# A one-core attention and expert layer: the written orders of all five engines and the products' banks replaced by a second set

## The diff under test

Nothing outside the five order strings differs: the same tasks, the same instructions, the same waits by data. The strings are written anew. Two lines of each side stand for the tables here (`...` marks what is left out); the first is of `PE_ORDER`, the second of `ACT_ORDER`.

```diff
-rt.0@01 rt.1@23 xt.0@01 qk.0.0.0@01 qk.0.0.1@23 su.0@01 su.1@45 gt.0.0.1@6 vm.0@01 su.2@23 qk.0.1.0@45 gt.0.0.2@6
...
-ex.3.0.3.3.1 Ac.3.1 Yc.3.0.3 Sd.3.0.2 Sd.3.0.3 Sd.3.0.1 Sd.3.0.0 yl.3.0 ye.3.0 Ac.3.0
...
+rt.0@01 rt.1@23 xt.0@45 su.1@23 gt.0.0.3@6 qk.0.0.0@45 qk.0.0.1@23 su.0@45 gt.0.0.1@1 su.2@56 qk.0.1.0@23 up.0.0.1@6
...
+Ac.3.1 Sd.3.0.2 yl.3.0 ye.3.0 Sd.3.0.3 Ac.3.0
```

More of the change, by code:

```diff
@@ new lines @@
+sc.1.1.0.0.1@56 mx.1.1.51@01 pv.1.0.3.3 ct.1.0.3@4 sc.1.1.0.1.0@23 mx.1.1.52@56 sc.1.1.0.1.1@01 pv.1.1.0.0
+mx.1.1.53@23 sc.1.1.0.2.0@01 sc.1.1.0.2.1@45 pv.1.1.0.1 sc.1.1.0.3.0@01 mx.2.0.0@23 sc.1.1.0.3.1@45 pv.1.1.0.2
+sc.1.1.0.4.0@01 mx.2.0.1@23 sc.1.1.0.4.1@45 pv.1.1.0.3 mx.2.0.2@01 sc.1.1.0.5.0@23 sc.1.1.0.5.1@56 pv.1.1.0.4
+sc.1.1.0.6.0@01 mx.2.0.3@23 sc.1.1.0.6.1@45 pv.1.1.0.5 sc.1.1.0.7.1@45 sc.1.1.0.7.0@23 mx.2.1.0@01 mt.1.1.1@6
+sc.1.1.1.0.0@45 pv.1.1.0.6 pv.1.1.0.7 mx.2.1.1@01 sc.1.1.1.0.1@23 sc.1.1.1.1.0@45 ct.1.0.1@6 mx.2.1.2@01
@@ new lines @@
+sc.1.1.1.1.1@23 ct.1.0.0@6 sc.1.1.1.2.0@45 ct.1.0.2@1 sc.1.1.1.2.1@23 pv.1.1.1.0 pv.1.1.1.1 sc.1.1.1.3.0@45
+mx.2.1.3@01 sc.1.1.1.3.1@23 sm.1.7@6 sc.1.1.1.4.1@45 mx.2.1.4@01 sc.1.1.1.4.0@23 pv.1.1.1.2 sc.1.1.1.5.1@45
+mx.2.1.5@01 sc.1.1.1.5.0@23 pv.1.1.1.3 pv.1.1.1.4 mx.2.1.6@45 sc.1.1.1.6.1@23 sc.1.1.1.6.0@01 pv.1.1.1.5 mx.2.1.7@23
+sc.1.1.1.7.0@45 sc.1.1.2.0.0@01 sm.2.0@6 sc.1.1.1.7.1@45 sc.1.1.2.0.1@23 pv.1.1.1.6 pv.1.1.1.7 mx.2.1.8@01
+sc.1.1.2.1.0@45 ac.1.0.0@6 ac.1.0.1 mx.2.1.9@23 sc.1.1.2.2.0@45 sc.1.1.2.1.1@01 pv.1.1.2.0 sc.1.1.2.3.0@23
@@ new lines @@
+mx.2.1.10@45 ac.1.0.2 sc.1.1.2.2.1@01 mx.2.1.11@23 sc.1.1.2.3.1@45 pv.1.1.2.1 pv.1.1.2.2 sc.1.1.2.4.1@01
+sc.1.1.2.4.0@23 mx.2.1.12@45 ac.1.0.3 gt.1.1.2@0 gt.1.1.1@2 gt.1.1.0@3 up.1.1.2@1 gt.1.1.3@5 up.1.1.0@4 up.1.1.1@0
+pv.1.1.2.3 pv.1.1.2.4 sc.1.1.2.5.0@45 sc.1.1.2.5.1@23 sc.1.1.2.6.1@01 ac.1.0.4 up.1.1.3@5 sc.1.1.2.6.0@23
+sc.1.1.2.7.1@01 pv.1.1.2.5 mx.2.0.4@01 sc.1.1.2.7.0@45 sc.1.1.3.0.1@23 pv.1.1.2.6 pv.1.1.2.7 mx.2.1.13@45
+sc.1.1.3.0.0@01 ac.1.0.5 mx.2.0.5@23 sc.1.1.3.1.0@45 ac.1.0.6 sc.1.1.3.2.0@23 mx.2.0.6@01 mx.2.0.7@45 ac.1.0.7
```

577 lines of the change are left out of this document (281 added, 296 removed).

## The computation

```python
xn = layernorm(x)                                  # over the last axis, no weights
# attention: 16 heads of 8, rope on Q and K, causal
qkv = xn @ Wqkv
scores = einsum('bhqd,bhkd->bhqk', rope(Q), rope(K)) / sqrt(8)
attn = softmax(where(causal, scores, lowest), axis=-1)
y = einsum('bhqk,bhkd->bhqd', attn, V).reshape(B, T, C) @ Wproj
# feed-forward: a gated MLP of 512 ...
mlp = silu(xn @ Wg + bg) * (xn @ Wu + bu) @ Wd + bd
# ... and 4 heads of 512 product-key experts, of which each row keeps 8
sc, ix = top_k(einsum('btphn,hkpn->pbthk', (xn @ Wq).reshape(...), keys), 8)
scores, pk = top_k(all 64 sums of a pair, 8)
w = silu(xn . down_embed[idx]) * softmax(scores)
x = x + y + mlp + sum over heads and experts of w * up_embed[idx]
```

## Baseline

| | us |
|---|---|
| median of 3 runs | 734.88 |
| lowest and highest | 732.57 and 736.01 |
| span of the profiled execution | 737.5 |
| busy: PE, DVE, ACT, POOL | 658.8, 591.9, 539.6, 446.4 |
| idle: DVE in 35.0 to 48.1 us; DVE in 48.1 to 660 us; ACT in 660 to 716 us | 10.1; 75.6; 7.0 |
| first maximum taken by DVE, start | 48.10 |

### One profiled run, no edit

How to read it: one execution, slowest core, us unless ns; L and a number is a source line. 1 busy time by engine, 2 the same in 40 slices (tenths; PEclk the granted TensorE clock), 3 DMA queues, 4 the chain that set the end, 5 groups by cost and what they waited for, 6 DMA issues and landing times. The chain is left out here.

```text
span 737.5 us, 15130 instructions
## 1 busy us (share of the span) xinstructions
PE 658.8 (89%) x5628; PEld 268.0 (36%) x5628; DVE 591.9 (80%) x1204; ACT 539.6 (73%) x833; POOL 446.4 (61%) x652
## 2 busy tenths in 40 slices
...
GB/s 145 103 127 49 73 36 24 47 14 3 2 14 20 54 74 61 15 71 20 1 10 21 17 80 63 21 76 13 2 14 31 4 14 1 16 32 16 8 15 38
DMA packets 36566, 26.67 MB, mean 36 GB/s; under 512 B 7084, under 2 KB 34092, under 8 KB 36492
## 3 DMA queue, kind: packets, MB, share of 16 engines
...
## 5 line engine op out<-in xcount | busy, mean ns | idle before, releaser
L1159 DVE TENSOR_REDUCE pmax<-banks 128x2 f32<-128x1024 f32 (+3 forms) x304 | 342.2, 1160 | 55.6 <-PE banks L1331 36.3
L1006 ACT ACTIVATE pT<-banks 128x1024 f32<-128x1024 f32 (+3 forms) x384 | 295.8, 810 | 74.1 <-PE banks L1359 54.7
L1373 PE MATMUL ybank<-pT,vaug 128*32 128x512 f32 (+3 forms) x1536 | 164.7, 512 | 2.0 <-ACT pT L1006 1.3
L870 POOL TENSOR_TENSOR ssum<-sim 128x512 f32<-128x512 f32 x128 | 145.6, 1143 | 22.9 <-DVE wsum L1206 18.8
L1350 PE MATMUL banks<-qs,ks 51*128 51x512 bf16 (+3 forms) x768 | 123.2, 336 | 22.8 <-ACT pT L1006 14.1
L1321 PE MATMUL banks<-ks,qs 48*128 48x512 bf16 (+3 forms) x768 | 113.4, 337 | 25.5 <-DVE pmax L1159 16.2
L1206 DVE SCALAR_TENSOR_TENSOR wsum<-ssum,best,wsum 128x512 f32<-128x512 f32 x128 | 125.2, 992 | 11.8 <-ACT wsum L1052 11.7
L1052 ACT ACTIVATE wsum<-ssum,wbias 128x512 f32<-128x512 f32 x128 | 90.3, 723 | 24.4 <-POOL ssum L870 22.2
L887 POOL TENSOR_TENSOR coef<-coef,wsum 128x512 f32<-128x512 f32 x64 | 85.4, 1334 | 20.9 <-DVE wsum L1206 20.5
L1350 PEld LDWEIGHTS banks<-qs,ks 51*128 51x128 bf16 x768 | 36.8, 94 | 133.0 <-ACT pT L1006 78.3
L1321 PEld LDWEIGHTS banks<-ks,qs 48*128 48x128 bf16 x768 | 33.1, 94 | 121.6 <-DVE pmax L1159 62.3
...
## 6 DMA issues: line engine op xcount, KB each, us to landing
...
xin<-in_L_attn_x SPq DMA_DIRECT2D x4, 512.0 KB, 5.4
...
```

What stands on the lines that cost most here:

```text
L870: g.tensor_tensor(ssum[:, m % NSS, :, :], s[:, h, 0:XI].unsqueeze(2).to_broadcast([P, XI, NKEYS]), s[:, RH + h:RH + h + 1, :].to_broadcast ...
L1006: a_.activation(pT[:, q % NPT, 2 * e:2 * e + 2, q0:CHUNK], pair(("sc", *n))[:, :, q0:CHUNK], ACT.Exp, scale=SCALE).then_inc(out_sem, 1)
L1159: v.tensor_reduce(pmax[:, c, i % TPC, k0 // CHUNK, js[0] // PP, :, js[0] % PP:js[-1] % PP + 1], pair(("mx", b, c, k))[:, :, 0:wd_ * len(js ...
L1373: ins = t_.matmul(ybank[32 * j:32 * j + 32, q0:CHUNK], vaug[:, b % 2, kt, v0:v0 + 32], pT[:, q % NPT, j, q0:CHUNK], start=kt == 0, stop=kt ...
```

## Measured

The kernel now needs 2.6% less time.

| | before | after |
|---|---|---|
| median of the runs, us (lowest to highest, runs) | 735.44 (732.57 to 738.43, 4) | 715.67 (713.64 to 717.9, 4) |
| span of the profiled execution | 737.5 | 711.8 |
| busy: PE, DVE, ACT, POOL | 658.8, 591.9, 539.6, 446.4 | 648.4, 576.8, 543.4, 440.1 |

The ratio is 0.9739, with a 95% interval of 0.9699 to 0.9779: about 20 us faster. The forecast was 724 us, minus 11; the time lies inside the range, some 8 us under the forecast. The rest of this text is about why the sign was right, why the size came out at about half, and which steps were wrong on the way.

A forecast was written before the change was run, and what follows sets the result against it. DVE was taken as the bound from 48.1 to 660 us, ACT leading to 716. Start minus 5, middle minus 5, ACT-led piece minus 1 make minus 11: span 737.5 to 726.5 us, median 724; 8-in-10 range 708 to 741.

The forecast's parts named there:

- The start: Around 35.0 to 48.1 us: DVE's rope product, statistics and key maxima move ahead of the first maximum; minus 5 us.
- with least to spare: From 48.1 to 660 us: DVE works 536.3 of 611.9 us, 88%, and waits only 75.6 us, nearly all for PE.
- the term of 1.5 us for the gather: At the start: two delays put back the gather of K, which the first product waits for; plus 1.5 us together.
- the start gives nothing: Rival, chance 0.16: gather of K and batch 2's load land late, first maximum at 53 us or so; 733 us.
- The middle: From 48.1 to 660 us: products with V stand further behind their scores, so DVE idles less; minus 5 us.
- A rule weighed: DVE's L1206 steps and POOL's two-input operations lock each other out; effect of the new order 0, plus or minus 4 us.
- The ACT-led piece: From 660 to 716 us: ACT leads and idles 7.0 us, its cover rises; minus 1 us, between 0 and minus 4.
- the tail: From the last product with V to the end: same chain as before; nothing, between minus 1 and plus 1.5 us.
- crowded banks: Rival, chance 0.20: in stage (1,1) score runs hold the banks, the maxima's products come late, DVE starves; 739 us, or 745.
- the change does less: Fourth case, chance 0.05: the change does less than its lists say, all moved steps lying off the path; 735 us.
- The covers multiply: Rival, chance 0.22: ACT and POOL wait much less and DVE's idle time falls by a quarter; 709 us.

The follow-up runs named there:

- e4: Before with L1206 reading one input in SBUF, not two, the multiplication by the expert's weight left out: 720.56 us, ratio 0.98.
- e5: After with before's order and banks up to 88 us, and quarter (1,1)'s last rotation steps and a gather brought forward: 706.87 us, ratio 0.9596.
- e3: After with L1206 reading one input in SBUF, not two, the multiplication by the expert's weight left out: 709.23 us, ratio 0.9626.
- e10: After with 100 of its 192 products with V moved earlier in TensorE's list, to before's distance from their scores: 770.99 us, ratio 1.0507.
- e11: Before with 118 of its products with V moved later in TensorE's list, to after's distance from their scores: 814.83 us, ratio 1.1102.

## Looking back

### Why the prediction was right, and where not

**In short.** The sign was right and the time lies in the range, but only in part for the reasons given. The start came out with the wrong sign, a loss by a late gather and a gain by fewer meetings were not in the sum, and errors of opposite sign cancelled. That the total came within 9 us is partly luck.

**What bounds the kernel.** DVE "with least to spare" is half borne out. Taking 32.4 us of L1206 from before gave 14.7 us (e4), but the same edit took 36.6 us from POOL, so it doesn't show that DVE alone sets the pace. In after PE has least to spare: it idles only 11.7 us from 260 to 692 us, and e5 passes on what it won at the second copy of (0,1) to the last copy of (3,0). Yet one input less in L1206 still gained 6.4 us in after (e3), so no engine sets the pace by itself.

**The start** failed, in sign and in step: minus 5 us forecast, plus 5.9 us at the first copy of ybank and still plus 5.4 at 261 us. Two steps failed. One is "a 512 KB load took about 6 us (5.4 us at the median of four), which gives 47 us": it took 13.1 us and was there at 54.1. The figure was right for before, where this very load took 6.4 us; what was wrong is to carry it into another order of the same queues. The other is the term of 1.5 us for the gather: its issue was late by 1.0 us, as forecast, and its first product by 4.5 us, because the transfer took longer as well. The load and the gather had each been priced as if the other weren't there. The prediction had the bound ("if the load or the gather lands 5 us late, nothing is left") and the rival (*the start gives nothing*, first maximum at 53 us or so). Neither named the second loss, the late gather of (1,1), with its split put off by 68 us. That edit stood in POOL's list as plainly as the two places I looked at, and I had costed no step of POOL's for itself. With both mended, after's lists run in 707 us (e5).

**The middle** hit the numbers that it set for itself, in part by luck. DVE waits 42.3 us for its maxima's products (forecast: about 42), the weight loads at L1350 wait 52.9 us for exponentials (about 55), and DVE's idle time over the stretch went from 75.6 to 70.7 us, as forecast by 5. But this 5 is the sum of 6.8 us more up to 100 us, which belongs to the start's loss, and 11.7 us less behind it, so the middle proper gave more than twice what was forecast. And the stretch itself shrank by 23 us (611.9 to 588.9): DVE's *work* in it fell by 18 us, 14.3 of them L1206 and some of the rest work now done before 48.1 us. "No task is removed, so each piece can only lose its idle time" was the sentence that failed: a step's duration is not fixed where it can be held by another engine. The distances of the products with V, from which minus 5 came, don't carry a gain alone (e10 and e11).

**A rule weighed** was set to 0, plus or minus 4 us. It was minus 14.3 us of work and, by e3 and e4, some 5 to 8 us of time. The prediction named the right test ("a busy time of L1206 other than 125 us by over 5") and the rule behind it, and it gave this case no chance of its own. That was the term most out of size for its weight. "Nothing in the lists says which way" was too quick: POOL's sums in after are released by the end of L1206 (75.3 us of waits, against 18.8), which might have been read from the two lists with durations laid beside them; it was not tried.

**The ACT-led piece and the tail.** ACT idles 2.6 us in the last 55 us before the last copy (55 - 52.39), 4.4 us less (forecast: 1 less, under 6 in all, and no more than 4). The tail is 19.8 us, against 21.5: a gain of 1.7 us that I had put at nothing.

**The sum.** In the profiled executions the start and the late gather cost 5.4 us instead of giving 5, and the rest gave 31 instead of 6: the sum missed by 15 us, and by 9 in the medians, because a start too good by 10 us stood against a rest too small by 25. The rivals *crowded banks* and *the change does less* are out. *The covers multiply* gave a time, 709 us, that lay as near to the result as the forecast did, but its mechanism, DVE's idle time down by a quarter, is only partly borne out: behind 100 us it fell by a sixth, 11.7 of 70.8 us.

**What stays open:** with one input, 20.3 us still lie between the two kernels behind the last copy of (0,1) (446.6 and 426.3 us to the last copy of (3,0)), less the 10.8 us by which after was behind at that copy (261.9 and 251.1), so 9.5 us at the last. They are many small waits of PE rather than one, and I found no single edit that carries them. Halving DVE's maxima in both kernels would have shown whether DVE or ACT feeds PE too late; it wasn't run.
